# Three value taps of image 1 per half by ScalarE and accumulating transfers, in an attention and RWKV kernel on eight cores

### What is the reference?

```python
# x: (16, 96, 64, 64); _gn: group norm of 32 groups
x = x + L0(_gn(x)); x = x + L1(_gn(x))

def L0(x):                                   # channel attention
    qkv = einsum('bchw,oc->bohw', x, w_qkv)  # 1x1, 96 -> 288
    qkv = depthwise_conv3x3(qkv, w_dw)       # 9 taps per channel
    q, k, v = split(qkv)                     # 4 heads of 24 channels
    q, k = l2norm(q), l2norm(k)              # over the 4096 pixels
    attn = softmax(einsum('bhcn,bhdn->bhcd', q, k) * temperature)
    return einsum('bchw,oc->bohw', attn @ v, w_proj)

def L1(x):                                   # RWKV, over 4096 tokens
    k, v, r = xs @ Wk.T, xs @ Wv.T, xs @ Wr.T
    h = sigmoid(r) * 0.5 * (wkv_scan(k, v) + flip(wkv_scan(flip(k), flip(v))))
    return layernorm(h) @ Wo.T
```

### What does the change do?

Image 1 gets three side taps per half in place of one, so VectorE does five of its taps per half in place of seven; image 0 keeps one and seven. The six side tiles of image 1 lie in `rise_space`, `keep_space`, `ring_space` and in spare room of `kv_space`, gained by cutting the ring of values from four slots to three. Image 0's first RWKV slots now wait for two of image 1's transfers. The products of zeros at the start grow from 12 of 96 x 192 to 24 of 128 x 256 and read `bonus_v`, cleared by VectorE. The written sequences of PE, ACT, DVE and the transfers are new throughout; their start and the part around image 1's value taps are shown.

```diff
...
 PASS = T // (2 * L)
 STEPS = 3 * PASS
-V_RING = 4
+V_RING = 3
 EDGES = {0: 1, 2: 2, PASS: 5, PASS + 2: 6, 2 * PASS: 9, 2 * PASS + 2: 10}
 ORDER = (3, 4, 2, 5, 1, 6, 0, 7)
...
-SIDE = 1
-VALUE_TAPS = TAPS - SIDE
+SIDES = (1, 3)
+VALUE_TAPS = tuple(TAPS - k for k in SIDES)
 HALVES = 2
...
 PE_RISES = (0, 12)
-WARM = 12
+WARM = 24
...
         gn2 = per_image("gn2", [C, 6])
-        v_total = per_image("v_total", [C, 2 * HALVES])
+        v_total = per_image("v_total", [C, HALVES + HALVES * SIDES[1]])
...
         qk_a, qk_b = ring_space[:, 0:2 * BOUT], gain_space[:, 0:BOUT]
-        side = [[rise_space[0:C, 0:T // HALVES], keep_space[0:C, 0:T // HALVES]], [ring_space[0:C, 0:T // HALVES]] * HALVES]
+        spare = kv_space[:, PADW * PADW + V_RING * L:]
+        side_space = [space[0:C, 0:T // HALVES] for space in (rise_space, keep_space, ring_space, spare)]
+        side = [side_space[0:2], [side_space[k] for k in (0, 1, 2, 3, 2, 3, 2, 3)]]
 
         bank = [ctx.enter_context(nc.psum_tensor(f"bank{k}", [128, TC], F32)) for k in range(8)]
...
         out_bank = [(bank[6],) * NC, tuple(bank[k] for k in (6, 7, 6, 7, 6, 7, 0, 1))]
-        square_space = [(rise_space[0:C, 0:2 * TC], rise_space[0:C, 2 * TC:4 * TC], keep_space[0:C, 0:2 * TC],
-                         keep_space[0:C, 2 * TC:3 * TC], keep_space[0:C, 3 * TC:4 * TC]),
+        square_space = [(top[0:C, 0:2 * TC], num[0:C, 0:2 * TC], den[0:C, 0:2 * TC], bonus_v[0][0:C, :], bonus_v[1][0:C, :]),
...
             else:
-                engine.wait_ge(S["v_sum"], count(0, "v_sum", 16 * HALVES * SIDE))
+                engine.wait_ge(S["v_sum"], count(1, "v_sum", 16 * 2))
 
...
                 acc = v_conv[n][:, half * T // HALVES:(half + 1) * T // HALVES]
-                pool.wait_ge(S["v_conv"], count(n, "v_conv", (half + 1) * VALUE_TAPS))
+                pool.wait_ge(S["v_conv"], count(n, "v_conv", (half + 1) * VALUE_TAPS[n]))
                 for m in taps:
-                    k = half * SIDE + m
+                    k = half * SIDES[n] + m
                     pool.wait_ge(S["side"], count(n, "side", k + 1))
                     if n or k:
 
                         pool.wait_ge(S["v_sum"], count(n, "v_sum", 16 * k))
-                    pool.dma_start(acc, side[n][half], accum_op=ALU.add).then_inc(S["v_sum"], 16)
+                    pool.dma_start(acc, side[n][k], accum_op=ALU.add).then_inc(S["v_sum"], 16)
 
             def add_mix(n, *chunks):
 
...
@@ -437,14 +438,15 @@
             pool.wait_ge(S["cleared"], 1)
             zero_borders(0, 0)
             zero_borders(0, 1)
-            clear_pad()
             zero_borders(1, 0)
             add_taps(0, 0, 0)
+            clear_pad()
+            add_taps(0, 1, 0)
+            add_taps(1, 0, 0, 1)
             zero_borders(1, 1)
-            add_taps(0, 1, 0)
-            add_taps(1, 0, 0)
+            add_taps(1, 0, 2)
             zero_borders(1, 2)
-            add_taps(1, 1, 0)
+            add_taps(1, 1, 0, 1, 2)
             zero_borders(1, 3)
             add_mix(0, *range(8))
             add_mix(1, *range(6))
...
 
-                pe.wait_ge(S["padded"], 1)
+                pe.wait_ge(S["blank"], 2)
                 for u in units:
-                    mm(qk_bank[0][0:C, 0:2 * C], attn[:, 0, :], attn[:, :, :].rearrange("c p o -> c (p o)"), start=True, stop=True).then_inc(S["warmed"], 1)
+                    mm(qk_bank[0][:, 0:256], bonus_v[0][:, 0:128], bonus_v[1][:, 0:256], start=True, stop=True).then_inc(S["warmed"], 1)
 
             def group_deviation(n):
                 pe.wait_ge(S["apart"], 16)
...
                 for c in chunks:
-                    pe.wait_ge(S["v_sum"], count(n, "v_sum", 16 * SIDE * (1 + c // (NC // HALVES))))
+                    pe.wait_ge(S["v_sum"], count(n, "v_sum", 16 * SIDES[n] * (1 + c // (NC // HALVES))))
...
                 pe.wait_ge(S["mix_sb"], count(n, "mix_sb", 1))
-                pe.wait_ge(S["v_conv"], count(n, "v_conv", HALVES * VALUE_TAPS))
-                pe.wait_ge(S["side"], count(n, "side", HALVES * SIDE))
-                for k in range(2 * HALVES):
+                pe.wait_ge(S["v_conv"], count(n, "v_conv", HALVES * VALUE_TAPS[n]))
+                pe.wait_ge(S["side"], count(n, "side", HALVES * SIDES[n]))
+                for k in range(HALVES + HALVES * SIDES[n]):
                     ins = mm(small[0:C, GN2[n] + 2:GN2[n] + 3], mixT[n][:, :], v_total[n][:, k:k + 1],
-                             start=(k == 0), stop=(k == 2 * HALVES - 1))
+                             start=(k == 0), stop=(k == HALVES + HALVES * SIDES[n] - 1))
                 ins.then_inc(S["v_mean"], 1)
 
             def group_mean2(n):
...
                        start=True, stop=True).then_inc(S["o"], 1)
 
-            warm(*range(6))
-            tap_weights(0, 1)
+            warm(*range(10))
+            tap_weights(0, 1, 2)
+            warm(*range(10, 14))
+            tap_weights(3)
+            warm(14)
+            tap_weights(4)
+            group_deviation(0)
+            warm(15, 16)
+            group_variance(0)
+            warm(17)
             group_mean(0)
-            group_deviation(0)
-            group_variance(0)
-            warm(6, 7)
-            tap_weights(2, 3)
+            warm(*range(18, 22))
             value_bias(0)
...
 
-            def side_tap(n, half):
+            def side_tap(n, half, *taps):
 
                 act.wait_ge(S["v1_sb"], pads(n) + (NC // 2 + 1, NC)[half])
-                if n:
-                    act.wait_ge(S["qk"], 2 * PAIRS)
-                    if half:
-                        act.wait_ge(S["v_sum"], count(1, "v_sum", 16 * SIDE))
-                tap = DVE_TAPS[VALUE_TAPS]
-                src, _ = half_view(n, half, tap)
-                run(side[n][half].rearrange("p (r w) -> p r w", w=HW), src, ACT.Copy, scale=dw_v[:, tap:tap + 1],
-                    accum_out=v_total[n][:, HALVES + half:HALVES + half + 1]).then_inc(S["side"], 1)
+                for m in taps:
+                    k = half * SIDES[n] + m
+                    if n and k < 2:
+                        act.wait_ge(S["v_sum"], count(0, "v_sum", 16 * (k + 1)))
+                    elif n:
+                        act.wait_ge(S["qk"], 2 * PAIRS)
+                        act.wait_ge(S["qk_taps"], 3 * TAPS)
+                        if k >= 4:
+                            act.wait_ge(S["v_sum"], count(1, "v_sum", 16 * (k - 1)))
+                    tap = DVE_TAPS[VALUE_TAPS[n] + m]
+                    src, _ = half_view(n, half, tap)
+                    run(side[n][k].rearrange("p (r w) -> p r w", w=HW), src, ACT.Copy, scale=dw_v[:, tap:tap + 1],
+                        accum_out=v_total[n][:, HALVES + k:HALVES + k + 1]).then_inc(S["side"], 1)
 
             def copy_qk(n, *pairs):
                 for pr in pairs:
...
                     act.wait_ge(S["centered"], count(n, "centered", c + 1))
-                    act.wait_ge(S["v_sum"], count(1, "v_sum", 16 * HALVES * SIDE))
+                    act.wait_ge(S["v_sum"], count(1, "v_sum", 16 * HALVES * SIDES[1]))
...
 
             def constants():
+                for tile in bonus_v:
+                    v.memset(tile[:, :], 0.0).then_inc(S["blank"], 1)
                 v.memset(eps[:, :], EPS).then_inc(S["eps"], 1)
...
                     else:
-                        dve.wait_ge(S["v_conv"], count(n, "v_conv", half * VALUE_TAPS + q))
-                    total = v_total[n][:, half:half + 1] if q == VALUE_TAPS - 1 else None
+                        dve.wait_ge(S["v_conv"], count(n, "v_conv", half * VALUE_TAPS[n] + q))
+                    total = v_total[n][:, half:half + 1] if q == VALUE_TAPS[n] - 1 else None
                     STT(acc, src, dw_v[:, tap:tap + 1], acc, ALU.mult, ALU.add, accum_out=total).then_inc(S["v_conv"], 1)
 
             def squared_norms(n):
...
                         else:
-                            dve.wait_ge(S["v_sum"], count(1, "v_sum", 16 * HALVES * SIDE))
+                            dve.wait_ge(S["v_conv"], count(1, "v_conv", HALVES * VALUE_TAPS[1]))
+                            dve.wait_ge(S["side"], count(1, "side", HALVES * SIDES[1]))
                     total = numer_bank[s % 2][:, :] if s < PE_NUMERATORS[n] else a
...
             moments_of(0)
             group_spread(0)
+            conv_weights(0, 1, 2)
+            value_weights(0)
+            out_gain()
+            conv_weights(3)
+            qk_weights()
             group_shift(0)
-            conv_weights(0)
-            value_weights(0)
-            conv_weights(1, 2)
-            qk_weights()
-            conv_weights(3, 4)
+            conv_weights(4)
             normalize(0, 0)
+            statistics(1, 0)
             qk_conv(0, 0)
-            out_gain()
+            statistics(1, 1, 2)
             qk_conv(0, 1)
-            statistics(1, 0, 1, 2)
-            qk_conv(0, *range(2, 8))
+            statistics(1, 3)
+            out_weights()
+            statistics(1, 4)
```

(230 more changed lines are left out.)

436 lines of the change are left out of this document (199 added, 237 removed).

### What did one profiled run look like?

How to read it: one execution, slowest core, us unless ns; L and a number is a source line. 1 busy time by engine, 2 the same in 40 slices (tenths; PEclk the granted TensorE clock), 3 DMA queues, 4 the chain that set the end, 5 groups by cost and what they waited for, 6 DMA issues and landing times. The chain is left out here.

```text
span 384.2 us, 5114 instructions; the slowest of 8 cores (376.2 to 384.2 us)
## 1 busy us (share of the span) xinstructions
PE 355.6 (93%) x1714; PEld 215.0 (56%) x1714; DVE 328.9 (86%) x456; ACT 238.7 (62%) x396; POOL 35.6 (9%) x81
## 2 busy tenths in 40 slices
PE   2999999999999999899999998999999988858994
PEld 2744699988897866456788774343323322212331
DVE  3243999999979998999989999849799799999984
ACT  1005383343577439788796584719699896866573
POOL 9120022000010000000020000000100000000031
PEclk9999999999999999999999998559999999998998
DMA  7993002407413470008140210102600110111255
GB/s 192 244 236 87 3 0 46 114 0 113 135 26 59 68 179 2 0 2 259 64 72 15 61 27 7 21 2 28 158 14 0 20 20 3 41 26 43 35 68 98
DMA packets 8770, 24.84 MB, mean 65 GB/s; under 512 B 2212, under 2 KB 2436, under 8 KB 8168
## 3 DMA queue, kind: packets, MB, share of 16 engines
q1 hardware_dynamic: 6720, 18.59, 18.8%
q0 software_dynamic: 2016, 5.90, 11.2%
q10 hardware_dynamic: 8, 0.02, 0.0%
HBM read 13.43 MB, written 5.90 MB: 50 GB/s over the span
## 5 line engine op out<-in xcount | busy, mean ns | idle before, releaser
L585 PE MATMUL bank<-w_qk,conv_a 128*128 128x192 f32 x288 | 56.1, 330 | 0.0
L585 PE MATMUL bank<-w_qk,conv_b 128*128 128x192 f32 x288 | 54.6, 326 | 0.0
L585 PEld LDWEIGHTS bank<-w_qk,conv_a 128*128 128x128 f32 x288 | 47.2, 189 | 9.7 <-issue 9.7
L585 PEld LDWEIGHTS bank<-w_qk,conv_b 128*128 128x128 f32 x288 | 48.1, 190 | 0.0
L1097 ACT ACTIVATE qk_sb<-bank 128x384 f32<-128x384 f32 x32 | 15.3, 483 | 36.7 <-PE bank L585 21.0
L1444 DVE SCALAR_TENSOR_TENSOR v_conv<-kv_space,vec,v_conv 96x2048 f32<-96x2048 f32 x14 | 32.8, 2341 | 2.1 <-ACT v_conv L1075 2.0
L1549 DVE TENSOR_TENSOR_SCAN top<-derived,top,bank 128x512 f32<-128x512 f32 x24 | 30.7, 1278 | 3.3 <-PE bank L679 1.5
L1599 DVE TENSOR_TENSOR_SCAN num<-keep_space,num,gain_space 128x512 f32<-128x512 f32 x24 | 30.7, 1281 | 2.9 <-PE bank L734 2.2
L1444 DVE SCALAR_TENSOR_TENSOR v_conv<-mix_space,vec,v_conv 96x2048 f32<-96x2048 f32 x14 | 32.8, 2345 | 0.2
L1575 DVE TENSOR_TENSOR_SCAN den<-keep_space,den,gain_space 128x512 f32<-128x512 f32 x24 | 30.7, 1277 | 2.7 <-ACT gain_space L1176 2.3
L598 PEld LDWEIGHTS bank<-qk_sb 128*96 128x96 f32 x256 | 24.3, 164 | 7.7 <-issue 5.2
(11 more groups left out here) (200 smaller groups left out, 666.3 us busy)
## 6 DMA issues: line engine op xcount, KB each, us to landing
xy<-x_dram SPq DMA_DIRECT2D x8, 384.0 KB, 9.5
out_dram<-v_conv POOLq DMA_DIRECT2D x14, 192.0 KB, 3.8
conv_c<-x_dram SPq DMA_DIRECT2D x12, 128.0 KB, 4.6
v_conv<-ring_space POOLq DMA_DIRECT2D x2, 768.0 KB, 8.6
out_dram<-xy SPq DMA_DIRECT2D x1, 1536.0 KB, 9.2
conv_a<-x_dram SPq DMA_DIRECT2D x8, 144.0 KB, 5.4
conv_b<-x_dram SPq DMA_DIRECT2D x8, 144.0 KB, 4.0
out_dram<-xy SPq DMA_DIRECT2D x1, 1152.0 KB, 6.3
```

The lines of the kernel that those rows point to most:

```text
L585: ins = mm(acc, rows, weight, start=(b == 0), stop=(b == 6))
```

### How long did it take before?

| | |
|---|---|
| median of 3 runs | 386.46 us (386.14 to 389.46) |
| profiled execution | 386.03 us, span of its slowest core 384.2 us |
| spans of the cores | 376.2 to 384.2 us |
| PE busy | 355.6 us (93%), 1714 instructions |
| PE weight loads (PEld) | 215.0 us (56%) |
| DVE busy | 328.9 us (86%), 456 |
| ACT busy | 238.7 us (62%), 396 |
| POOL busy | 35.6 us (9%), 81 |
| transfers that add a side tap, 768 KB | 8.6 us from issue to landing |

### Faster or slower?

Run time went down by 2.4%.

The changed kernel takes 377.36 us (median of 4 runs, 375.71 to 377.64) against 386.39 us before (median of 4): a ratio of 0.9759, with a 95% interval of 0.9724 to 0.9795, so it is faster by 9.0 us. In the experiments one die often held a lower clock: the times of the first four leave such executions out, which leaves one of seven, 386.05 us, for the kernel before beside them, and the last two, where nearly all were such, are compared by the spans of the cores of the other die.

What follows compares the result with a forecast made beforehand. TensorE and VectorE were taken as almost full from about 40 to 240 us, VectorE leading afterwards. Of 9.4 plus 2.5 us a little under half, 5.5 us, was counted: 386.5 - 5.5 = 381.0 us, range 374.5 to 388.0.

Steps and rivals of the forecast that it cites:

- the four taps, 9.4 us of VectorE: Image 1's value taps: four leave VectorE at 2.341 us each, 9.4 us of its work.
- 2.5 us of statistics: Start: image 1's statistics move into VectorE's 8.8 us wait for ScalarE's first tap, filling perhaps 2 to 3 us.
- those queues mostly idle: Image 1's value taps: four more accumulating transfers run on queues that are mostly idle.
- ScalarE has room for the copies before 160 us: Image 1's scaled copies: ScalarE has room before 160 us, but only 6.6 us of slack between 160 and 200 us.
- the rival of the prediction: Up to 240 us TensorE limits and loaded ScalarE delivers exponentials late to the scans: 390.5 us; slower by over 1%, 0.16.
- the copies' 8.0 us: ScalarE's four added scaled copies at 1.993 us, 8.0 us in all; half exposed in the slower case.
- the hole between 240 and 260 us doesn't close: At 240 to 260 us VectorE, busy 13.47 of 20 us, waits 5.0 us for projection products; less work beside won't close it.
- a term that the sum had at nothing: Products of zeros: they run where TensorE has little else to do; no gain was counted for them.

Runs made afterwards that it cites:

- the first four: Zeros alone in the kernel before, 385.37 to 389.01 us; changed kernel with 96 x 96 zeros, 388.01 to 390.28, one side tap, 378.67, block 2's normalization moved, 372.07.
- the last two: Kernel before with the changed kernel's zeros and start sequence, 381.17 us; the changed kernel as it is, timed again on the same chip, 378.87 us.

### Why was the prediction right in direction and wrong in its reasons?

**The main cause.** The gain of 9.0 us comes from the first 40 us. The change makes the products of zeros at the start larger and more (24 of 128 x 256 in place of 12 of 96 x 192) and puts them among the small products there. With them TensorE works at the higher clock from 7.4 us on, where before it worked at the lower one until 35.5 us. The first convolution product starts 9.5 us earlier (31.8 us in place of 41.3), and the end comes 9.1 us earlier on the median core. On the two profiled cores that were slowest, 5.5 us of the lead arise between the first 1x1 product and the first one of the value channels (12.8 us before, 7.3 after) and 4.2 us ahead of that. With the zeros and the sequence of the start alone put into the kernel before, the spans of cores 4 to 7 fell from 382.2 to 370.4 us; with the whole change they were 372.4 us on the same chip. By the shortest of these spans it is 376.0, 367.9 and 368.2 us. So all the rest, the side taps and the ring of three among it, costs 0.3 to 2 us. The other way round it is the same: with the clock of the start taken back, by zeros on a smaller part of the array, the changed kernel took 388.01 to 390.28 us beside 386.05 us for the kernel before.

**Step: the four taps, 9.4 us of VectorE, and 2.5 us of statistics, counted at a little under half, 5.5 us.** The size of the work was right: a tap takes 2340 ns, a copy on ScalarE 1993 ns. Its worth in this kernel was not. With the two taps per half put back the kernel took 378.67 us, 1.3 us more than changed (2.5 us by the median core; the two were timed apart). The saved time was spent in new waits. The lead over before was 17.4 us at image 0's last residual, in part because two taps now stand behind it, and was down to 6.1 us at image 1's last query and key copy. Without the longest of these waits the taps show more: with one call of ScalarE moved the kernel took 372.07 us, on one chip with the 378.67 us of the kernel with the taps put back, 6.6 us less. The two differ in both things, so not all of it need be the taps'.

**Where it went.** POOL's accumulating transfers for image 1 now run during most of the load of image 1's block 2 (5.9 to 10.7 us of it over the cores); before, one ran beside its first 2.9 to 3.8 us. The issue of that load by SyncE in the changed kernel, with those of POOL around it (start us, us):

```profile
122.25 6.53 SPq L302 DMA_DIRECT2D conv_a<-x_dram  x4
...
130.68 3.58 SPq L302 DMA_DIRECT2D conv_c<-x_dram  x3
```

```profile
120.18 0.79 POOL L428 DMA_DIRECT2D v_conv<-keep_space  x1 [7.63 <-DMA v_conv<-rise_space]
...
130.04 0.79 POOL L428 DMA_DIRECT2D v_conv<-ring_space  x1 [7.90 <-DMA v_conv<-keep_space]
```

The load's packets took up to 14.3 us in place of at most 9.4 before. On the slowest core ScalarE reached the call that needs them at 133.9 us and sat until 140.0 us, with step 1's exponentials waiting behind in its sequence (its timeline; the idle time and what ended it in brackets):

```profile
140.00 1.35 ACT L1053 ACTIVATE conv_a<-conv_a,gshift,gscale 128x1152 f32<-128x1152 f32 x1 [6.07 <-DMA conv_c<-x_dram]
```

Before, the same call waited too, but only 2.4 to 3.4 us over the eight cores; now it is 2.3 to 6.5 us. VectorE and TensorE then sat 4.9 and 4.0 us, and TensorE's clock fell between 141 and 145 us for 3.4 to 6.8 us on seven cores. The eighth had the wait of 2.3 us, kept its clock and has the shortest span, 369.2 us. With this one call moved behind the exponentials the kernel took 372.07 us, 5.3 us less than the 377.36, though timed apart from it; by the median core it is 3.8 us. The stall isn't the whole loss: VectorE's other two new waits, 4.5 and 3.9 us, lie ahead of it, at 119 to 123.5 and 131 to 134.6 us, and moving the call left 4.5 and 3.0 us of them. The Trainium skill, page "DMA: Bandwidth & Descriptors", section "Issuing engines are not separate DMA queues", has transfers from all issuing engines on the same 16 DMA engines, where they interleave; the longer load beside the accumulating transfers agrees with that. The prediction called those queues mostly idle, which holds as an average (DMA share 0.30 between 120 and 160 us before) and not in the stretch where the load and the transfers meet (0.82 between 120 and 140 us after).

**Step: ScalarE has room for the copies before 160 us.** That held: busy 29.91 of 40 us between 80 and 120 us, with four of the six copies in it. What hurt was its order, not its load. So the rival of the prediction, late exponentials, did come, though by a wait for a load and not by the copies' 8.0 us.

**Step: the hole between 240 and 260 us doesn't close.** It closed mostly: VectorE is busy 18.51 us in place of 13.47, with the clock at 0.83 in place of 0.55, and the wait for projection products fell from 5.0 to 1.5 us. This was worth about 3 us. From image 1's last query and key copy to its first `climb` the kernel before took 33.6 to 40.1 us over the eight cores, the changed one 33.5 to 35.1; the medians of the two landmarks lie 37.3 and 34.1 us apart. What differs is how long the clock stays low there: before, 20.5 us on two cores, 17.1 on one, 10.2 on two, 3.4 on one and not at all on two, and the spans of the last three are the shortest (376.2 to 378.7 us); after, 6.8 us at most. All five traces with the changed sequence have 6.8 us at most there, the three with the old one up to 17.1 or 20.5. So it goes with the sequence behind the start, of which nothing here tells which part does it.

**The sum.** Forecast were 5.5 us, from the taps and the statistics; 9.0 us came, from the clock at the start. On the median core the lead is 9.5 us at the first convolution product, 6.1 us at image 1's last query and key copy, 9.3 us at its first `climb` and 9.1 us at the end: what the middle of the kernel lost, the shorter low clock near 240 us gave back. That the time lies in the range is luck: it is there by a term that the sum had at nothing. The stall at ScalarE's call (worth 3.8 to 5.3 us) is more than the 0.3 to 2 us that the rest of the change costs, so without it the rest would gain some 2 us: the kernel with the call moved has a median span of 368.5 us on cores 4 to 7, against 370.4 us for the start alone, an estimate, as the two ran on different chips. The ring of three and the new sequence behind the start were not run by themselves.

### What carries over to other kernels?

Set the duration of TensorE's first real products against the same shape later in the trace, whatever clock the page shows at the start; if they take much longer (1048 ns against 606 here), ask what the engine did before, and fill the start with products on the whole array, among the small and waiting ones too. When work goes from a full engine to copies and transfers, look at what loads are under way in that stretch and at which call in an engine's sequence waits for them, ahead of work that others need: moving one such call was worth 3.8 to 5.3 us, and with the call in its way the four taps were worth 1.3 to 2.5 us. Tell the worth of a saving by its lead at landmarks through the kernel, not by the busy time that it removes, and ask at each landmark whether work was saved or only moved behind it. Compare all cores before a row of the slowest one is taken for the kernel's: the low clock near 240 us lasted 20.5 us on that one and nothing on two others.

### What did the runs show of the hardware?

- TensorE kept the higher clock through the start with products of zeros on 128 x 128 of the array, and lost it for 17.1 us or more with equally many and equally long ones on 96 x 96, although both start at 2.0 us and keep it equally busy (7.99 of 8 us up to 10 us).
- Products on at most 96 rows, all but without a pause from 7.0 us on, left the clock low until 33.3 to 36.7 us.
- A product of 512 columns took 1048 ns at the lower clock and 606 ns at the higher, less than a factor of 2; one of 192 columns 538 and 326 ns.
- The load of a block, 11 transfers of 128 to 144 KB, took 8.7 to 9.8 us from first to last packet where an accumulating transfer of 768 KB ran beside it for 2.9 to 3.8 us, and 10.3 to 14.3 us where such transfers ran beside it for 5.9 to 10.7 us.
